# Fourier layers of a vision tower: where VectorE makes each layer's small weights, and which matmuls wait for them

### What is the reference?

```python
# x: (32, 64, 64, 1); 32 channels, 4 layers, 12 x 12 low and high modes
def fourier_layer(x, fw_i):
    x_ft = jnp.fft.rfft2(x, s=(M, N), norm='ortho')
    w_lo = fw_i[0, ..., 0] + 1j * fw_i[0, ..., 1]
    w_hi = fw_i[1, ..., 0] + 1j * fw_i[1, ..., 1]
    lo = jnp.einsum('bixy,ioxy->boxy', x_ft[:, :, :M1, :M2], w_lo)
    hi = jnp.einsum('bixy,ioxy->boxy', x_ft[:, :, -M1:, :M2], w_hi)
    out_ft = jnp.zeros(x_ft.shape, dtype=x_ft.dtype)
    out_ft = out_ft.at[:, :, :M1, :M2].set(lo)
    out_ft = out_ft.at[:, :, -M1:, :M2].set(hi)
    return jnp.fft.irfft2(out_ft, s=(M, N), norm='ortho')

h = conv1x1(h, p_w, p_b)
for i in range(4):
    x1 = fourier_layer(h, fw[i])
    x1 = jax.nn.relu(conv1x1(x1, w1_w[i], w1_b[i]))
    x1 = conv1x1(x1, w2_w[i], w2_b[i])
    h = h + x1
h = conv1x1(jax.nn.relu(conv1x1(h, q1_w, q1_b)), q2_w, q2_b)
# then latent attention, feed-forward, similarity attention, memory attention
```

### What does the change do?

`small_weights` no longer makes `hw` and is called by VectorE after its copy of the third mixing block (of twelve); `hw` is made by `head_weights` in four quarters, after the copies of the blocks 4, 6, 8 and 10 (counted from 0). `ready` therefore rises twice in a layer. The mixing matmuls wait for `dc_in` alone, the `w1` matmuls for the first rise of `ready`, and the chunks for the second.

```diff
--- before.py
+++ after.py
@@ -447,7 +447,7 @@
                     wait_for(m, pe, td, d + by_dve(j - 4))
 
             wait_for(m, pe, signed, l + 1)
-            wait_for(m, pe, ready, l + 1)
+            wait_for(m, pe, dc_in, 2 * l + 1)
             j = 0
             for blk in range(BLOCKS):
                 slot(j)
@@ -460,6 +460,7 @@
                         if i == BM - 1:
                             ins.then_inc(full, 1)
                 j += 2
+            wait_for(m, pe, ready, 2 * l + 1)
             for blk in range(BLOCKS):
                 slot(j)
                 taken(2 * blk + 1)
@@ -477,6 +478,7 @@
                     ins.then_inc(full, 1)
                     j += 1
             assert j == HEADPART
+            wait_for(m, pe, ready, 2 * l + 2)
             size = SHORT if last else FULL
             w = ring_waits(pe, *chunk_bases(l, 0, size)[1:])
             for i in range(8):
@@ -639,13 +641,17 @@
                     rows = slice(64 * mem, 64 * mem + 64)
                     item(j, [lambda j=j, rows=rows, blk=blk: copy(g[rows, BN * blk:BN * blk + BN], ring[j % 4][rows, 0:BN])])
                     j += 1
+                if me == 1 and blk == 2:
+                    small_weights(e, l)
+                if me == 1 and blk % 2 == 0 and blk >= 4:
+                    head_weights(e, l, (blk - 4) // 2)
             for blk in range(BLOCKS):
                 item(j, [lambda j=j, blk=blk: copy(
                     gv[:, blk // 2, :, BM * (blk % 2):BM * (blk % 2) + BM].rearrange("p b x -> p x b"),
                     ring[j % 4][:, 0:BN].rearrange("p (x b) -> p x b", b=B))])
                 if blk == 0 and me == 1:
                     e.wait_ge(ta, a + by_act(j))
-                    e.wait_ge(ready, l + 1)
+                    e.wait_ge(ready, 2 * l + 1)
                     e.tensor_scalar(gv[0:CH, 0, :, 0], gv[0:CH, 0, :, 0], dc[:, 0:1], None, ALU.add).then_inc(dc_in, 1)
                 j += 1
             for p in range(PAIRS):
@@ -680,6 +686,22 @@
             e.wait_ge(td, dcount + 1)
             e.tensor_scalar(specf[0:CH, 0:B], specf[0:CH, 0:B], dc[:, 1:2], None, ALU.add).then_inc(dc_in, 1)
 
+        def small_weights(dve, l):
+            at_l = bass.ds(l, 1)
+            dve.wait_ge(dc_in, 2 * l + 1)
+            dve.tensor_copy(w1[:, :], m["mix1"][:, at_l, :].rearrange("p l o -> p (l o)"))
+            dve.tensor_copy(w2[:, :], m["mix2"][:, at_l, :].rearrange("p l o -> p (l o)"))
+            dve.tensor_scalar(dc[:, 0:1], m["dc1"][:, at_l], float(S), None, ALU.mult)
+            dve.tensor_scalar(dc[:, 1:2], m["dc2"][:, at_l], float(S), None, ALU.mult).then_inc(ready, 1)
+
+        def head_weights(dve, l, part):
+            k = 2 * OG * NQ // 4
+            at = slice(k * part, k * part + k)
+            ins = dve.tensor_tensor(hw[:, at, :], grow(C("eye32"), 1, k),
+                                    grow(m["head_w"][:, bass.ds(l, 1), at].rearrange("p l c -> p (l c)"), 2, 32), ALU.mult)
+            if part == 3:
+                ins.then_inc(ready, 1)
+
         def take_z(e, copy, me, f, j, i):
             p, c = divmod(i, 2)
             if j % 2 == me:
@@ -796,22 +818,10 @@
                 def relu(o, i):
                     return dve.tensor_scalar(o, i, 0.0, None, ALU.max)
 
-                def small_weights(l):
-                    at_l = bass.ds(l, 1)
-                    dve.wait_ge(dc_in, 2 * l + 1)
-                    dve.tensor_copy(w1[:, :], m["mix1"][:, at_l, :].rearrange("p l o -> p (l o)"))
-                    dve.tensor_copy(w2[:, :], m["mix2"][:, at_l, :].rearrange("p l o -> p (l o)"))
-                    dve.tensor_scalar(dc[:, 0:1], m["dc1"][:, at_l], float(S), None, ALU.mult)
-                    dve.tensor_scalar(dc[:, 1:2], m["dc2"][:, at_l], float(S), None, ALU.mult)
-                    dve.tensor_tensor(hw[:, :, :], grow(C("eye32"), 1, 2 * OG * NQ),
-                                      grow(m["head_w"][:, at_l, :].rearrange("p l c -> p (l c)"), 2, 32), ALU.mult).then_inc(ready, 1)
-
                 for start_at_one in (td, dc_in, q_in):
                     dve.sem_inc(start_at_one, 1)
                 with dve.Fori(0, LAYERS - 1) as l:
-                    small_weights(l)
                     take_layer(dve, dve.tensor_copy, relu, 1, l, False)
-                small_weights(LAYERS - 1)
                 take_layer(dve, dve.tensor_copy, relu, 1, LAYERS - 1, True)
```

### What does the profiler show before the change?

The page is one execution under the profiler, slowest core; times in us unless marked ns, Lnnn a source line. Parts: engine busy times, 40 slices in busy tenths (PEclk is TensorE's granted clock), DMA queues, the critical chain, the costliest instruction groups (busy, mean ns, idle before and its releaser), DMA issues.

```text
span 2966.5 us, 66203 instructions
## 1 busy us (share of the span) xinstructions
PE 2607.7 (88%) x23763; PEld 1984.0 (67%) x23763; DVE 1746.5 (59%) x5017; ACT 1374.7 (46%) x2757; POOL 1166.1 (39%) x1069
## 2 busy tenths in 40 slices
PE   5999989999999898649509999999999999999997
PEld 2665665557555734423308888888888888888887
DVE  2343243325333533465587877888778878878753
ACT  0232233223222321124207766667766666677664
POOL 2010000001000000000066777777777777777774
PEclk9999979997999798558659999999999999999998
DMA  2100010001000000000331212211212211121111
GB/s 82 65 1 0 0 66 1 0 0 65 1 0 0 1 0 5 2 0 1 104 90 46 51 50 52 50 50 49 52 51 51 51 50 50 50 51 51 50 50 37
DMA packets 45615, 105.83 MB, mean 36 GB/s; under 512 B 22963, under 2 KB 23283, under 8 KB 44595
## 3 DMA queue, kind: packets, MB, share of 16 engines
q0 software_dynamic: 33792, 69.27, 9.2%
q1 hardware_dynamic: 11510, 32.30, 3.2%
HBM read 100.97 MB, written 0.53 MB: 34 GB/s over the span
## 4 chain that ended last, share of the span: by engine, by line
POOL 33%; issue 11%; DVE 4%; PE 2%; DMA 0%; ACT 0%; SPq 0%; POOLq 0%; DVEq 0%; ACTq 0%
POOL me_got L2100 33%; DVE me_places L1683 0%; DVE me_places L1682 0%; PE me_bank L1783 0%; PE me_bank L1769 0%; DMA me_causal<-in_causal 0%; DVE me_kv L2274 0%; DVE me_places L1684 0%; DVE me_work L2272 0%; DVE me_pos L1590 0%; DVE me_pos L1581 0%; DVE me_work L1583 0%; PE me_bank L1832 0%; PE me_bank L1868 0%; DVE me_kv L1699 0%
## 5 line engine op out<-in xcount | busy, mean ns | idle before, releaser
L2100 POOL DMA_INDIRECT me_got<-in_table,me_rows x1024 | 1079.7, 1054 | 320.8 <-issue 311.4
L1783 PE MATMUL me_bank<-me_tab,me_wt 128*128 128x128 f32 x4096 | 582.0, 286 | 33.9 <-ACT me_wt L1795 30.3
L1783 PEld LDWEIGHTS me_bank<-me_tab,me_wt 128*128 128x128 f32 x4096 | 505.9, 194 | 74.1 <-issue 51.4
L1769 PEld LDWEIGHTS me_bank<-me_split,me_spread 128*128 128x128 bf16 x6144 | 394.4, 99 | 69.2 <-issue 4.1
L1795 ACT ACTIVATE me_wt<-me_bank 128x512 f32<-128x512 f32 x512 | 305.6, 597 | 287.6 <-PE me_bank L1774 280.7
L1769 PE MATMUL me_bank<-me_split,me_spread 128*128 128x128 bf16 x6144 | 435.6, 222 | 0.4 <-DVE me_split L1740 0.4
L1789 ACT ACTIVATE me_penalty<-me_bank,me_threshold 128x512 bf16<-128x512 f32 x512 | 348.7, 681 | 82.3 <-PE me_bank L1759 78.7
L370 POOL TENSOR_SCALAR mixw<-mixw,const 128x4608 f32<-128x4608 f32 x4 | 47.7, 11926 | 685.4 <-DMA mixw<-in_mixw 685.4
L570 PE MATMUL bank<-relu,head_now 128*128 128x512 f32 x512 | 273.3, 626 | 0.0
L578 PEld LDWEIGHTS bank<-const,relu 128*128 128x128 f32 x1536 | 201.7, 192 | 91.8 <-issue 91.8
L1774 PE MATMUL me_bank<-me_penalty,me_minus 128*128 128x512 bf16 x512 | 198.1, 387 | 36.0 <-issue 36.0
(11 more groups left out here) (320 smaller groups left out, 3932.3 us busy)
## 6 DMA issues: line engine op xcount, KB each, us to landing
mixw<-in_mixw SPq DMA_DIRECT2D x4, 4608.0 KB, 13.8
me_got<-in_table,me_rows POOLq DMA_INDIRECT x1024
me_got<-in_spread SPq DMA_DIRECT2D x1, 2048.0 KB, 7.4
const<-in_const SPq DMA_DIRECT2D x1, 594.5 KB
xin<-in_xin SPq DMA_DIRECT2D x1, 536.0 KB
me_got<-in_table,me_rows_cls POOLq DMA_INDIRECT x32, 2.6
out_h<-h SPq DMA_DIRECT2D x1, 512.0 KB, 4.4
tok_const<-in_tok_const SPq DMA_DIRECT2D x1, 194.0 KB, 2.4
```

The lines of the kernel that those rows point to most:

```text
L1769: pe.matmul(bank[DS[n % 2]][:, 128 * i:128 * i + 128], spread[:, 4 * (n % BATCHES) + i, :], split[k][:, tokens(n)], start=(i == 0 and k == ...
L1783: ins = pe.matmul(o, wt[:, n % 2, 128 * i:128 * i + 128], tab[:, d, 4 * b + i, :], start=(b == 0 and i == 0), stop=(b == BATCHES - 1 and i ...
L2100: pool.indirect_dma_start(got[:, hd, j, :], None, io["table"], bass.IndirectOffsetOnAxis(rows[:, side, hd, j:j + 1], 0)).then_inc(gathered ...
```

### What were the times without the change?

| | |
|---|---|
| median of 3 runs | 2970.06 us (2967.25 to 2970.36) |
| profiled execution: its own time | 2968.34 us |
| its span in the trace | 2966.5 us |
| TensorE busy (PE) | 2607.7 us, 88% |
| TensorE weight load (PEld) | 1984.0 us, 67% |
| VectorE busy (DVE) | 1746.5 us, 59% |
| ScalarE busy (ACT) | 1374.7 us, 46% |
| mean granted TensorE clock | 0.915 |

### What happened to the run time?

The edit saved 0.87% of the run time.

The changed kernel takes 2944.41 us (median of 4 runs, 2942.95 to 2945.81) against 2970.21 us before: a ratio of 0.9913, 95% interval 0.9896 to 0.993. That is 25.8 us less, where 10.5 us had been forecast.

A forecast was written before the change was run, and what follows sets the result against it. The prediction took TensorE to bound the kernel where the change acts, standing still only at each layer's head. Removed waits of 11.3 us less 0.8 us for added waits gave 10.5 us saved: 2959.5 us, range 2953 to 2966.

The forecast's parts named there:

- The removed waits return 11.3 us: At the head of each layer, TensorE's wait while VectorE makes small weights goes: 2.8, 2.9, 2.9 and 2.7 us.
- 0.64 us stay in a looped layer: At a looped layer's head, the 0.64 us TensorE needs after its release before the first mixing matmul stays.
- The mixing keeps its pace of 2.56 us a block: In the mixing, VectorE copies 0.56 us and idles 2.00 us for TensorE; no gain was counted there.
- the clock, but as a danger alone: Behind the mixing, one more chunk of head matmuls at low clock costs 20 us, giving 2979 us; chance of slower 0.03.
- VectorE's copies of the mixing blocks have room for the moved work: Between mixing copies, 2.00 us idle fits small copies (0.8 us together) or a head-weights quarter (0.6 us); nothing added.
- Two more waits in each layer on TensorE cost 0.8 us: On TensorE, two added, long satisfied waits per layer cost an estimated 0.2 us a layer, 0.8 us in all.

### Why was the prediction wrong: right direction, more than half of the gain missed?

The prediction forecast a gain of 10.5 us, 11.3 us of waits less 0.8 us for two more of them; the kernel gained 25.8 us. The main cause of the outcome: the change shortened TensorE's pause before the last layer's mixing from 3.53 to 0.83 us, and with that its clock did not fall from 2.4 to 1.2 GHz there. The mixing's blocks took 1.40 us instead of 2.56, and that mixing 17.03 us instead of 30.98: 13.95 us, more than all the waits that the change removed. (A block is 12 modes on two halves, 48 matmuls in the record; ScalarE copies one half and VectorE the other.)

**The removed waits return 11.3 us: too much.** The prediction took the whole time in which VectorE makes the small weights (2.8, 2.9, 2.9 and 2.7 us) as returned, and let 0.64 us stay in a looped layer. The first and last layer returned 2.93 and 2.70 us. The second and third returned 1.11 and 1.66 us; between the bias and the mixing 2.44 and 1.88 us stay. VectorE's work had covered time that TensorE needs for its own loop. With the changed kernel's loop of TensorE written out as straight code the pause before the mixing fell from 3.17 and 2.61 us to 0.83 in both. The starts brought 8.4 us in all, and the four mixings, priced at nothing, 15.5 us.

**The mixing keeps its pace of 2.56 us a block: this is the step that failed.** The sum held no term for it. The prediction read 0.56 us of copy and 2.00 us of waiting for TensorE, rightly took TensorE as the limit, and then used 2.56 us as a property of the work. It was that of the work at half the clock. The profile's page of before had it in its clock line, a 7 in each of the three slices that hold the mixings of the second, third and last layer (the slice is 74.2 us long, the slow mixing 31 us, so the page does not show the half that the prediction says it does); after the change the last of these reads 9. The prediction named the clock, but as a danger alone: a shift might leave one more chunk of head matmuls at the low level, 20 us. Of that, 1.9 us came. It did not ask why the clock fell where it did, in or right behind the very pause that the change shortens (at 681.2 and 971.4 us, where the mixings started at 682.83 and 971.99).

**That the pause does it was shown in both directions.** The kernel before, every wait kept, with four matmuls of no use to fill its last pause took 2954.44 us instead of 2970.23, and its last mixing ran at 1.40 us a block from 972.53 on, where it had run at 2.56 us from 971.99 on. The changed kernel with its last layer alone put back took 2960.56 us instead of 2944.41. With only the last layer changed the kernel took 2953.32 us, although that mixing stood 9.35 us later than in the changed kernel. Of the 25.8 us, the first three layers make 9.7 us and the last one 16.

**Why only the last layer.** In the looped layers pauses of 3.17 and 2.61 us were left, and the clock fell 2.0 and 2.3 us into the mixing. A pause of 0.83 us is a border case. With TensorE's loop written out (2924.19 us) it stood before three mixings, and of these the second layer's stayed fast. In a later run of the same code, with one more copy on VectorE that held nothing up, the fast and the slow ones changed places in the profiled execution, and four runs spread from 2896.24 to 2926.97 us, 2918.88 us in the median. With the 0.83 us filled by one matmul all three were fast, and four runs beside those lay within 1.6 us at 2895.11. The Trainium skill's page "TensorE: Matmul & The Clock Gate" (Part 1: The HAM clock gate) says that the chip's sampling of TensorE's activity runs freely and does not restart with the kernel, so that the same kernel may see its clock change at different points; the spread of the unfilled kernel agrees. Why the changed kernel, with its one pause of 0.83 us, kept within 2942.95 to 2945.81 us in four runs is not settled. That its last layer is fast by a favourable position, and not for good, is an inference from the written-out kernels, in which the same pause before the same mixing had both outcomes; it is not shown.

**VectorE's copies of the mixing blocks have room for the moved work: right.** The small weights (0.23 us and less each) and the quarters of the head's weights (0.69 us, forecast 0.6) lie between copies that are due every 2.56 us. At 1.40 us a block the room is tight, 0.56 + 0.69 = 1.25 us, and still held: the copy behind a quarter came at 969.18 where 969.18 was due.

**Two more waits in each layer on TensorE cost 0.8 us: too much.** The 0.2 us a layer was a guess that no row gives. Where the `w1` matmuls begin, behind the first added wait, the step from the last mixing matmul to the next stage's first is 0.22 us in each looped layer, before and after. Where the first chunk begins, behind the second, the step grows from 0.11 to 0.18 us in the looped layers and stays 0.11 us in the last. That is 0.2 us in all. Beside it 1.5 us were gained in the stages between the mixings, and 1.9 us lost behind the last one to dips of the clock.

**The first layer** ran its mixing at 2.56 us a block in every kernel, with the pause at 4.96, 2.04 or 1.17 us. The granted clock reads 1.00 there in the kernel before and in the changed one, yet 80 matmuls in 4 us is the pace seen elsewhere at 0.50, and with TensorE's loop written out the record gives 0.50 for this stretch. The Trainium skill's page "TensorE: Matmul & The Clock Gate" (Part 1: The HAM clock gate, its caveats on the trace) warns that these clock events are not always reliable on trn2; the pace beside the reading of 1.00 agrees with that.

### What carries over to other kernels?

Before a wait of TensorE is priced, read the granted clock in the stage behind it: where the clock falls in or behind the pause, the pause costs its own length and, here, 2.56 us a block instead of 1.40 in all that follows, until a later stage brings the clock back. A duration read at the low clock is no property of the work. Where a wait cannot go, a few matmuls into a dead bank can hold the clock up: here they gave 15.8 us with every wait kept, and 24 to 29 us in the median (2918.88 and 2924.19 us to 2895.11) where only 0.83 us of pause were left. A loop can hold a pause of its own, too.

### What did the runs show of the hardware that was not expected?

- Once low, the clock stayed low for the whole mixing, 31 us in which TensorE reads 100% busy; once high, it stayed high through its 17 us when no pause stood ahead. In the second layer after the change it came back some 3 us into the next stage, which starts at 419.30 (0.50 in 420 to 422, 0.94 in 422 to 424).
- Behind a pause of 0.83 us the clock fell in two of three mixings of one execution, 2.8 and 2.2 us after the pause's end, and not in the other; with the pause filled it fell in none of the three.
- From the bias to the first matmul it took TensorE 2.4 and 1.9 us in the second and third layer, at the start of a pass of its loop, and 0.1 us in straight code. The runs do not split this into the branch, the loading of instructions and the rest.
- TensorE's first mixing matmul started 0.26 us after a copy of 2.29 us had begun on VectorE, although the semaphores that it waits for are raised behind that copy in VectorE's program. The copy held up nothing.
